# Routing lists of a mixture of experts: GpSimd multiplies by the token numbers, VectorE weighs one round behind

**Trace summary.** The page is one execution under the profiler, slowest core; times in us unless marked ns, Lnnn a source line. Parts: engine busy times, 40 slices in busy tenths (PEclk is TensorE's granted clock), DMA queues, the critical chain, the costliest instruction groups (busy, mean ns, idle before and its releaser), DMA issues. The chain is left out here.

```text
span 1554.8 us, 23311 instructions
## 1 busy us (share of the span) xinstructions
PE 1348.3 (87%) x8240; PEld 1169.6 (75%) x8240; DVE 951.3 (61%) x1455; ACT 637.8 (41%) x990; POOL 717.9 (46%) x525
## 2 busy tenths in 40 slices
PE   5999999997499999999995226999999999999994
PEld 4888888886368778788784225899988888888883
DVE  5454444443256569899988868547655655566562
ACT  4222222122255355545551100426565556555652
POOL 1323333321444344345431000027888888888883
PEclk9999999999699999999996558999999999999997
DMA  5000000000123323324321030265688787777765
GB/s 220 15 15 13 13 13 0 13 0 1 49 85 129 99 95 109 122 99 139 104 94 41 27 132 0 68 217 145 122 195 191 151 203 146 152 156 160 155 134 72
DMA packets 59337, 151.36 MB, mean 97 GB/s; under 512 B 14514, under 2 KB 14770, under 8 KB 55844
## 3 DMA queue, kind: packets, MB, share of 16 engines
q0 software_dynamic: 34592, 80.59, 24.0%
q1 hardware_dynamic: 24692, 70.06, 13.2%
HBM read 160.23 MB, written 33.03 MB: 124 GB/s over the span
## 5 line engine op out<-in xcount | busy, mean ns | idle before, releaser
L2000 PE MATMUL m_g_ps<-m_xT_halves_sb,m_w_halves_sb 128*128 128x256 f32 x2640 | 334.9, 287 | 31.3 <-DVE m_w_halves_sb L1767 26.4
L2000 PEld LDWEIGHTS m_g_ps<-m_xT_halves_sb,m_w_halves_sb 128*128 128x128 f32 x2640 | 324.1, 194 | 40.6 <-issue 20.5
L1681 POOL DMA_INDIRECT out<-m_y_rows_sb,m_y_at_sb x94 | 185.7, 1975 | 44.4 <-issue 21.4
L1367 PE MATMUL k_g_ps<-cols_halves,k_w_halves_sb 128*128 128x512 f32 x768 | 184.7, 397 | 5.2 <-DVE k_hidden_halves_sb L1254 3.8
L1379 PE MATMUL k_d_ps<-k_w_halves_sb,k_hidden_halves_sb 128*128 128x512 f32 x768 | 185.7, 395 | 0.0
L1649 POOL DMA_INDIRECT m_x_rows_sb<-xn_rows,m_x_at_sb x94 | 106.9, 1137 | 152.9 <-PE m_x_ps L1985 114.9
L1367 PEld LDWEIGHTS k_g_ps<-cols_halves,k_w_halves_sb 128*128 128x128 f32 x768 | 145.6, 191 | 36.9 <-issue 4.9
L1379 PEld LDWEIGHTS k_d_ps<-k_w_halves_sb,k_hidden_halves_sb 128*128 128x128 f32 x768 | 142.9, 189 | 31.5 <-issue 2.9
L2016 PE MATMUL m_d_ps<-m_w_halves_sb,m_hidden_halves_sb 128*128 128x512 f32 x660 | 160.1, 392 | 0.0
L531 PE MATMUL proj_ps<-attn_w_halves_sb,hT_halves_sb 128*128 128x512 f32 x576 | 143.5, 403 | 1.6 <-DVE hT_halves_sb L371 1.6
L2016 PEld LDWEIGHTS m_d_ps<-m_w_halves_sb,m_hidden_halves_sb 128*128 128x128 f32 x660 | 120.5, 188 | 22.8
(11 more groups left out here) (232 smaller groups left out, 2267.4 us busy)
## 6 DMA issues: line engine op xcount, KB each, us to landing
k_w_raw_sb<-ffn_w SPq DMA_DIRECT2D x64, 512.0 KB, 3.6
xin_sb<-x SPq DMA_DIRECT2D x8, 512.0 KB, 3.4
k_x_sb<-x SPq DMA_DIRECT2D x8, 512.0 KB, 4.2
k_vT_sb<-ctx SPq DMA_DIRECT2D x8, 512.0 KB, 3.5
xn_rows<-k_xn_rows_of_batch_sb SPq DMA_DIRECT2D x8, 512.0 KB, 3.0
m_x_rows_sb<-xn_rows SPq DMA_DIRECT2D x8, 512.0 KB, 4.0
out<-acc SPq DMA_DIRECT2D x16, 256.0 KB, 4.3
scores_masked_sb_sb<-attn_w SPq DMA_DIRECT2D x3, 1024.0 KB, 6.3
```

The lines of the kernel that those rows point to most:

```text
L1367: last = pe.matmul(gps[:, c, :], w1(par, x, k, c), cols[:, y, k, bass.ds(j * TB, TB)], start=(m == 0 and k == 0), stop=(m == 2 and k == KC ...
L1681: pool.indirect_dma_start(out, bass.IndirectOffsetOnAxis(y_at[:, g.par, h:h + 1], 0), y[:, g.par, h, :], None, compute_op=ALU.add)\
L2000: last = pe.matmul(gps[:, g.par, part, c, :], w1h[:, g.par, i, w:w + P], xh[:, g.par, j, k, :], start=(m == 0 and k == 0), stop=(m == 2 an ...
```

**Timings so far.**

- time, median of 3 runs: 1554.25 us (1554.05 to 1554.49)
- profiled execution: time, span: 1556.61 us, 1554.8 us
- busy: PE, DVE, ACT, POOL: 1348.3, 951.3, 637.8, 717.9 us
- first compare of the list rounds starts: 934.90 us
- first and last matmuls of the list rounds start: 938.95 us, 966.95 us
- granted TensorE clock over the span: 0.942

**Computes.**

```python
logits = x.astype(jnp.float32) @ gate_w.T
scores = jax.nn.sigmoid(logits)
_, topk_idx = lax.top_k(scores + expert_bias[None, :], TOP_K)     # TOP_K = 4
topk_w = jnp.take_along_axis(scores, topk_idx, axis=-1)
topk_w = topk_w / jnp.sum(topk_w, axis=-1, keepdims=True)
combine = jnp.zeros((T, E)).at[jnp.arange(T)[:, None], topk_idx].set(topk_w)
...
def step(acc, ws):
    wg, wu, wd, cw = ws
    return (acc + cw[:, None] * _swiglu_ffn(x, wg, wu, wd), None)
routed, _ = lax.scan(step, jnp.zeros_like(x), (w_gate, w_up, w_down, combine.T))
shared = _swiglu_ffn(x, sw_gate, sw_up, sw_down)
return (routed + shared)
```

**Modification.** The token-number multiply of each round moves from VectorE to GpSimd, which has a loop over the eight rounds for it. On VectorE the weighing of a round comes after the compares of the next one, and waits for GpSimd's product (`ids_made`), since the weighing overwrites the row tile that the product reads. The one counter `hot_made` is split in four. The number of buffers and the compares' wait on `list_up` stay.

```diff
@@ gpsimd
                 pool.memset(ones[:, :], 1.0).then_inc(const_set, 1)
+                pool.wait_ge(const_loaded, 16)
...
+                for q in range(HOTS):
+                    par, s = q % 2, q * HT % NT
+                    pool.wait_ge(row_hot_made, q + 1)
+                    pool.tensor_tensor(hot_row[:, par, :, 0, :], hot_row[:, par, :, 1, :],
+                                       each(token_no[:, s:s + HT], LR), ALU.mult).then_inc(ids_made, 1)
@@ vector
                     if q > 1:
                         dve.wait_ge(list_up, q - 1)
-                    ids, ws = hot_row[:, par, :, 0, :], hot_row[:, par, :, 1, :]
-                    dve.tensor_tensor(ws, each(row_start[:, k, t], LR), across(row_starts, LR), ALU.is_equal)\
-                       .then_inc(hot_made, 1)
-                    dve.tensor_tensor(hot[:, par, :, :], each(column[:, k, t], P), across(columns, P), ALU.is_equal)\
-                       .then_inc(hot_made, 1)
-                    dve.wait_ge(hot_made, 4 * q + 1)
-                    dve.tensor_tensor(ids, ws, each(token_no[:, t], LR), ALU.mult).then_inc(hot_made, 1)
-                    dve.wait_ge(hot_made, 4 * q + 3)
-                    dve.tensor_tensor(ws, ws, each(wk[:, k, t], LR), ALU.mult).then_inc(hot_made, 1)
+                    dve.tensor_tensor(hot_row[:, par, :, 1, :], each(row_start[:, k, s:s + HT], LR),
+                                      across(row_starts, LR), ALU.is_equal).then_inc(row_hot_made, 1)
+                    dve.tensor_tensor(hot[:, par, :, :], each(column[:, k, s:s + HT], P), across(columns, P),
+                                      ALU.is_equal).then_inc(hot_made, 1)
+
+                def weigh(q):
+                    par, k, s = q % 2, q * HT // NT, q * HT % NT
+                    dve.wait_ge(row_hot_made, q + 1)
+                    dve.wait_ge(ids_made, q + 1)
+                    dve.tensor_tensor(hot_row[:, par, :, 1, :], hot_row[:, par, :, 1, :],
+                                      each(wk[:, k, s:s + HT], LR), ALU.mult).then_inc(weighed, 1)
...
                 for q in range(HOTS):
                     hots(q)
+                    if q:
+                        weigh(q - 1)
+                weigh(HOTS - 1)
                 lists()
@@ tensor
                 for q in range(HOTS):
-                    pe.wait_ge(hot_made, 4 * q + 4)
+                    pe.wait_ge(hot_made, q + 1)
+                    pe.wait_ge(weighed, q + 1)
```

More of the change, by code:

```diff
@@ L1542, in moe_phase @@
         rt = sem("routing_step")
+        row_hot_made = sem("row_hot_made")
         hot_made = sem("hot_made")
+        ids_made = sem("ids_made")
+        weighed = sem("weighed")
         list_made = sem("list_made")
@@ L1614, in moe_phase, with each, across @@
         with nc.Block() as block:
+            def each(v, n):
+                return bcast(v.rearrange("p (t o) -> p t o", o=1), [P, HT, n])
+            def across(v, n):
+                return bcast(v.rearrange("p (o c) -> p o c", o=1), [P, HT, n])
             @block.sync
@@ L1827, in hots @@
                 def hots(q):
-                    par, k, t = q % 2, q * HT // NT, slice(q * HT % NT, q * HT % NT + HT)
+                    par, k, s = q % 2, q * HT // NT, q * HT % NT
                     if q > 1:
                         dve.wait_ge(list_up, q - 1)
[L1833 to L1837, removed]
-                    ids, ws = hot_row[:, par, :, 0, :], hot_row[:, par, :, 1, :]
-                    dve.tensor_tensor(ws, each(row_start[:, k, t], LR), across(row_starts, LR), ALU.is_equal)\
-                       .then_inc(hot_made, 1)
-                    dve.tensor_tensor(hot[:, par, :, :], each(column[:, k, t], P), across(columns, P), ALU.is_equal)\
-                       .then_inc(hot_made, 1)
-                    dve.wait_ge(hot_made, 4 * q + 1)
-                    dve.tensor_tensor(ids, ws, each(token_no[:, t], LR), ALU.mult).then_inc(hot_made, 1)
-                    dve.wait_ge(hot_made, 4 * q + 3)
-                    dve.tensor_tensor(ws, ws, each(wk[:, k, t], LR), ALU.mult).then_inc(hot_made, 1)
+                    dve.tensor_tensor(hot_row[:, par, :, 1, :], each(row_start[:, k, s:s + HT], LR),
[3 more added lines that the diff above has]
+                def weigh(q):
+                    par, k, s = q % 2, q * HT // NT, q * HT % NT
+                    dve.wait_ge(row_hot_made, q + 1)
+                    dve.wait_ge(ids_made, q + 1)
+                    dve.tensor_tensor(hot_row[:, par, :, 1, :], hot_row[:, par, :, 1, :],
+                                      each(wk[:, k, s:s + HT], LR), ALU.mult).then_inc(weighed, 1)
                 def lists():
```

**Outcome.** Change in run time: +2.2%.

The changed kernel takes 1592.18 us (median of 6 runs, 1586.95 to 1598.75), the kernel before 1554.36 us beside it (1552.42 to 1563.17). The ratio is 1.0225, 95% interval 1.0193 to 1.0257: slower by about 38 us, where 13 were forecast. The profiled execution after, 1587.10 us, is one of the two quickest of the six.

The account below looks back on a forecast made before the run. List rounds bound the end: first matmuls 1.1 us later, ending at 945.0, six rounds of 5.84 to 980.1, last matmuls ending at 982.9 in place of 969.8, 13.1 us later; 1567.5 us, between 1564 and 1578.

Parts of the forecast that it names:

- The row of waits: In the list rounds, weighing, matmuls and next compares run one after the other: 5.84 us a round in place of 3.8.
- the rival that this wait does not bind: List rounds: VectorE runs without a pause, each round saves the 0.86 us multiply, kernel about 1548 us; faster got 0.04.
- TensorE's clock: List rounds: granted clock taken to stay at 1.00, a round's matmuls at 2.83 us, TensorE working 2.83 of 5.84 us.
- Its price in the worst case: List rounds, clock falling in the pauses: a round's matmuls up to 4.95 us, up to 2.1 more each, 1580 us at worst.
- GpSimd's product beside VectorE: List rounds: GpSimd's token multiply, estimated at 1.8 us for 128x752, fits beside the other work of a round.

**Why the prediction had the direction and missed the size.**

The main cause of the 38 us: weighing one round behind, with two buffers, makes the compares of a round wait for matmuls that wait for the weighing just ahead of them, so VectorE and TensorE take turns; and TensorE's clock is at or near its low level when each pause ends, so that a round's matmuls took 4.4 to 5.4 us in place of 2.8. The list rounds, 34.9 us before, took 71.4. With the product back on VectorE and the lag alone, the kernel took 1596.59 us beside 1562.24 of the kernel before, and the list rounds 67.4 us. With the product on GpSimd and the lag undone, it took 1561.78 beside 1556.08. With the lag kept and a third buffer, 1560.33 beside 1556.08.

- **The row of waits: held.** The prediction had weighing, matmuls and compares run one after the other, 5.84 us for a round. With GpSimd's product held back until the weighing had ended, and the pauses of TensorE filled with matmuls that nothing waits for, the rounds lasted 5.90 us each, and the list rounds 49.7 us, 14.8 longer than before; 13.1 had been forecast. The row compare of the second round, which ran beside GpSimd's first product and took 2.18 us in place of 0.94, is most of the difference. In the changed kernel VectorE waited 4.5 to 5.5 us in a round for the matmuls, so the rival that this wait does not bind is out.
- **TensorE's clock: the step that failed.** The prediction took the likeliest case to be a clock that stays at 1.00 with TensorE busy half the time, because it had stayed there with 14.07 us busy of 19.10; in that stretch TensorE waited 1.00 us between two rounds' matmuls, not 3. It named the fall, at 1580 us, but left that outside its range, which ended at 1578. Measured, the matmuls of a round took 4.4 to 5.4 us in place of 2.8 at a granted clock of 0.50 to 0.64. It fell even with the short pause that had been forecast: with the product kept out of VectorE's way and 3.1 us of pause, the matmuls of a round still took 4.25 to 5.35 us, at 0.50 to 0.65. Filling the pauses with matmuls that nothing waits for held the clock at 1.00 and took 13.6 us off the list rounds; with the product held back as well, the filling was worth 10.6 us (60.3 to 49.7).
- **Its price in the worst case: too small as well.** A round's matmuls were priced at 4.95 us at most, from the first round of the kernel before, in which the granted clock was 0.56 on the mean. A round wholly at 0.50 took 5.35 us. The 1580 us had the dearer matmuls in six rounds, where seven follow the first.
- **GpSimd's product beside VectorE: the other step that failed.** The prediction had it fit beside the other work of a round at an estimated 1.8 us. Held back into VectorE's wait it took 1.44 us, less than that. Beside VectorE it took 2.36 us, and the weighing 2.18 us in place of 0.94, ending 0.80 us after the product. The product in its turn ended 1.30 us after the column compare that was running when it started, and that compare kept its 1.22 us. So the two engines take turns. Holding the product back was worth 11.1 us of the list rounds at the low clock (71.4 to 60.3) and 8.1 us with the clock held (57.9 to 49.7).

The Trainium skill, "SBUF — State Buffer", section "SBUF: two separate sides", says that VectorE and GpSimd share a pair of ports that one of them holds for a whole instruction, and counts among the cases a VectorE operation with two inputs in SBUF against a GpSimd operation that reads SBUF. By that rule the weighing would do its work after the product has ended, and the trace agrees: it ends 0.80 us after the product, and takes 0.94 us apart from it.

The sum: 14.8 us of waits, 8.1 of the two engines taking turns and 10.6 of the clock make 33.5 of the 36.5 us. The remaining 3.0 appear only when the last two are there together. Most of it is time in the matmuls: in all rounds together they took 37.7 us in the changed kernel, with pauses of 4.36 us, and 35.3 with the product held back and pauses of 3.1. That the longer pause is the reason is likely, but not shown by one execution of each.

The lag and the move were also of no use where they did no harm: with a third buffer, where no row of waits is left, a round lasted 4.08 us, against 3.81 before the change. From the start of one VectorE instruction to that of the next, the multiply that was spared had taken 0.97 us, and the weighing took 2.10 in place of 0.86, so 1.24 was lost to GpSimd's product.

**What to carry to other kernels.**

When a step is put one round behind, count the buffers again: if the step now stands just ahead of the wait for a buffer, and that buffer comes free only after the step has run, the pipeline has turned into a row. When a chain makes TensorE pause, price its matmuls at the low clock first, from rows with pauses of that length, and not from a stretch in which it was busier. Before an elementwise step is given to GpSimd, look for a stretch in which VectorE waits: beside a VectorE operation of the same kind the two only took turns here.

**What had not been expected of the hardware.**

The granted clock was high in the pauses and low in the work: 0.76 to 0.90 in the pauses of 4.3 us and 0.50 to 0.64 in the matmuls behind them, from round to round. A clock averaged over the list rounds would hide that the matmuls had the low part. Adding 60 matmuls of no use to the result made the kernel quicker: it was 23.8 us slower than the kernel before in place of 37.8, and its list rounds took 57.9 us in place of 71.4. The Trainium skill, "TensorE: Matmul & The Clock Gate", section "HAM oscillation — how this bites in real kernels", tells of a kernel in which the wait ahead of each group of matmuls has the next group begin at the low clock; the trace agrees, with 0.50 and 0.64 in the groups behind the pauses of 4.3 us.

What remains open: which operand the two engines contend for was not tried, as by a VectorE operation with one input in SBUF. Why the matmuls of a round took 4.4 us in some rounds and 5.4 in others, and why the runs of the changed kernel spread over 11.8 us, was not explained either.
